# Graph network kernel: the dense rounds of three engines written out, and the last step's row stores one tile later

## The diff under test

`rounds` gets an argument `looped`, off by default: VectorE, ScalarE and TensorE get every dense round written out, and SyncE keeps its loop. In the last message step GpSimd's list has the stores of tile i-3 behind the loads of tile i+2, where it had those of tile i-2; the output rows get a third buffer, and VectorE's last step is written out as well, so that the buffer can be chosen by i % 3.

```diff
--- before.py
+++ after.py
@@ -48,8 +48,12 @@
         body(i, i % 2, i == n - 1)
 
 
-def rounds(eng, body, first, n):
-
+def rounds(eng, body, first, n, looped=False):
+
+    if not looped:
+        for r in range(first, n + 6):
+            body(r, r % LANES)
+        return
 
     steady = (n - LANES) // LANES
     for r in range(first, LANES):
@@ -292,7 +296,8 @@
         XB = HR
         Gs = carve(128, T)
         Qs = carve(128, T)
-        OB = carve(P, 2, J * D)
+        OB_pair = carve(P, 2, J * D)
+        OB = [OB_pair[:, 0, :], OB_pair[:, 1, :], sb("OB_third", [P, J * D])[:, :]]
         hot = carve(12, T).bitcast(bf16).rearrange("p (b t) -> p b t", b=2)
 
         banks = [bank(f"bank{i}") for i in range(8)]
@@ -422,7 +427,7 @@
         b_q = sem("b_q")
         b_q_turned = sem("b_q_turned")
         b_o = sem("b_o")
-        b_o_put = [sem(f"b_o_put{b}") for b in range(2)]
+        b_o_put = [sem(f"b_o_put{b}") for b in range(3)]
 
 
         A_STEPS = ("leaky", "same", "back", "carry", "max", "lift", "decay_arg", "weight_arg", "weighted", "sum_w", "sum_v")
@@ -548,7 +553,7 @@
                 if tile(r, 2) is not None:
                     store_pairs(r + 2, lane(2))
 
-            rounds(sp, dense_round, -2, NT)
+            rounds(sp, dense_round, -2, NT, looped=True)
 
 
             bcast = lambda ap: ap.partition_broadcast(128)
@@ -800,12 +805,13 @@
                                              bass.IndirectOffsetOnAxis(ap=idx[:, i * J + j:i * J + j + 1], axis=0),
                                              ).then_inc(b_rows_in[b], 16)
 
-                def put_rows(i, b):
-
+                def put_rows(i):
+
+                    b = i % 3
                     pool.wait_ge(b_o, i + 1)
                     for j in range(J):
                         p.indirect_dma_start(out, bass.IndirectOffsetOnAxis(ap=put_idx[:, i * J + j:i * J + j + 1], axis=0),
-                                             OB[:, b, j * D:(j + 1) * D], None, bounds_check=N - 1,
+                                             OB[b][:, j * D:(j + 1) * D], None, bounds_check=N - 1,
                                              oob_is_err=False).then_inc(b_o_put[b], 16)
 
                 def step(i, b, last):
@@ -813,8 +819,8 @@
                         fetch(i + 2, b)
                     if t < STEPS - 1:
                         step_own_low(pool, p, t, i)
-                    elif not (isinstance(i, int) and i < 2):
-                        put_rows(i - 2, b)
+                    elif i >= 3:
+                        put_rows(i - 3)
 
                 if t:
 
@@ -825,10 +831,10 @@
                 fetch(1, 1)
                 for i in range(ET):
                     step(i, i % 2, i == ET - 1)
-            put_rows(ET - 2, (ET - 2) % 2)
-            put_rows(ET - 1, (ET - 1) % 2)
-            for b, n in ((0, (ET + 1) // 2), (1, ET // 2)):
-                pool.wait_ge(b_o_put[b], 16 * J * n)
+            for i in range(ET - 3, ET):
+                put_rows(i)
+            for b in range(3):
+                pool.wait_ge(b_o_put[b], 16 * J * ((ET + 2 - b) // 3))
 
         @block.vector
         def _(dve):
@@ -1140,8 +1146,8 @@
                 def residual(i, b):
                     dve.wait_ge(b_q_turned, i + 1)
                     dve.wait_ge(b_x1_in[b], uses(i, b, MOVED) + MOVED)
-                    need(dve, b_o_put[b], uses(i, b, 16 * J))
-                    v.tensor_tensor(OB[:, b, :], XB[:, b, :], banks[6][0:P, :], ALU.add).then_inc(b_o, 1)
+                    need(dve, b_o_put[i % 3], i // 3 * 16 * J)
+                    v.tensor_tensor(OB[i % 3], XB[:, b, :], banks[6][0:P, :], ALU.add).then_inc(b_o, 1)
 
                 def step(i, b, last):
                     first = isinstance(i, int) and i == 0
@@ -1194,7 +1200,11 @@
                 sum_messages(0, 0)
                 mask(1, 1)
                 sum_lows(0, 0)
-                run(dve, step, ET, 3)
+                if t < STEPS - 1:
+                    run(dve, step, ET, 3)
+                else:
+                    for i in range(ET):
+                        step(i, i % 2, i == ET - 1)
             readout(ET - 1, (ET - 1) % 2)
             residual(ET - 1, (ET - 1) % 2)
```

## The computation

```python
def layer0(h, src, dst, W, a):                 # attention, 4 heads
    wh = (h @ W).reshape(n, 4, 32)
    e = leaky_relu(s_src[src] + s_dst[dst], 0.2)
    w = segment_softmax(e, dst)
    return segment_sum(w[:, :, None] * wh[src], dst, n)

def layer1(features, src, dst, etypes, ...):
    h = features
    for _ in range(3):
        t = einsum('nd,kod->kno', h, W_et) + b_et[:, None, :]
        a = segment_sum(t[etypes, src], dst, n)
        h = gru_cell(a, h, W_ih, b_ih, W_hh, b_hh)   # two products of 384 outputs, sigmoid, sigmoid, tanh
    gate = sigmoid(concatenate([h, features], axis=1) @ i_w.T + i_b)
    return gate * (h @ j_w.T + j_b)

x = x + layer0(relu(layernorm(x)), src, dst, W, a)
x = x + layer1(relu(layernorm(x)), src, dst, edge_type_4, ...)
```

## Baseline

| | |
|---|---|
| median of 3 runs | 2472.88 us |
| the profiled execution, its own time | 2472.57 us |
| its span in the trace | 2470.8 us |
| busy: TensorE (PE) | 2103.6 us, 85% |
| busy: VectorE (DVE) | 2008.9 us, 81% |
| busy: ScalarE (ACT) | 1416.4 us, 57% |
| busy: GpSimd (POOL) | 1715.1 us, 69% |
| mean granted TensorE clock | 0.913 of full speed |

### One profiled run, no edit

How to read it: one execution, slowest core, us unless ns; L and a number is a source line. 1 busy time by engine, 2 the same in 40 slices (tenths; PEclk the granted TensorE clock), 3 DMA queues, 4 the chain that set the end, 5 groups by cost and what they waited for, 6 DMA issues and landing times. The chain is left out here.

```text
span 2470.8 us, 36345 instructions
## 1 busy us (share of the span) xinstructions
PE 2103.6 (85%) x8234; PEld 1374.2 (56%) x8234; DVE 2008.9 (81%) x3789; ACT 1416.4 (57%) x2629; POOL 1715.1 (69%) x1586
## 2 busy tenths in 40 slices
PE   5999999999999999999666555499969996888887
PEld 3666666666666666666433333256645664555454
DVE  5988898898898898898588888599969995766665
ACT  4888888888888888888333233145533443222222
POOL 3766776776776776777788888378847773566665
PEclk8999999999999999999866666699989998999988
DMA  3575444444444444444344444222212222111221
GB/s 108 130 136 128 133 134 131 135 133 130 138 129 131 141 129 129 142 127 123 107 128 123 122 126 126 58 49 59 59 42 51 59 59 50 35 47 50 52 54 40
DMA packets 250622, 245.83 MB, mean 99 GB/s; under 512 B 66388, under 2 KB 190105, under 8 KB 250514
## 3 DMA queue, kind: packets, MB, share of 16 engines
q1 hardware_dynamic: 190265, 199.82, 29.0%
q0 software_dynamic: 59200, 44.60, 8.4%
q10 hardware_dynamic: 1048, 0.40, 0.1%
HBM read 84.79 MB, written 160.40 MB: 99 GB/s over the span
## 5 line engine op out<-in xcount | busy, mean ns | idle before, releaser
L713 POOL TENSOR_TENSOR arena<-arena 128x500 f32<-128x500 f32 x300 | 377.3, 1258 | 300.2 <-ACT arena L1213 297.1
L799 POOL DMA_INDIRECT work<-h_rows,h_idx x300 | 399.5, 1332 | 124.2 <-issue 89.4
L1213 ACT ACTIVATE arena<-bank,bias_g 128x500 f32<-128x500 f32 x600 | 375.2, 684 | 7.7 <-PE bank L1455 5.8
L1224 ACT ACTIVATE bank<-bank,bias_i 128x500 f32<-128x500 f32 x300 | 196.9, 656 | 172.5 <-DVE bank L875 172.5
L1572 PE MATMUL bank<-work,Wet 128*128 128x500 f32 x600 | 274.2, 601 | 18.4 <-DVE work L1117 18.4
L1449 PE MATMUL bank<-arena,Whh 128*128 128x500 f32 x600 | 270.2, 586 | 0.0
L875 DVE SCALAR_TENSOR_TENSOR bank<-bank,bias_h,arena 128x500 f32<-128x500 f32 x300 | 222.6, 742 | 53.5 <-issue 41.9
L1451 PE MATMUL bank<-parts,Whh_part 128*128 128x500 f32 x600 | 255.9, 427 | 10.9 <-ACT arena L1213 7.8
L1422 PEld LDWEIGHTS bank<-ident,arena 128*125 128x125 f32 x1200 | 171.6, 190 | 158.8 <-issue 147.3
L1455 PE MATMUL bank<-parts,Whh_part 128*128 128x500 f32 x600 | 239.1, 398 | 19.5 <-DVE parts L895 16.0
L885 DVE SCALAR_TENSOR_TENSOR bank<-arena,bank 128x500 f32<-128x500 f32 x300 | 203.8, 679 | 57.1 <-ACT bank L1224 56.8
(11 more groups left out here) (183 smaller groups left out, 5258.0 us busy)
## 6 DMA issues: line engine op xcount, KB each, us to landing
h_rows<-arena SPq DMA_DIRECT2D x100, 448.0 KB
h_rows<-arena SPq DMA_DIRECT2D x200, 224.0 KB
arena<-in_x SPq DMA_DIRECT2D x100, 224.0 KB
out<-arena SPq DMA_DIRECT2D x100, 224.0 KB
h_rows<-work SPq DMA_DIRECT2D x75, 224.0 KB
work<-slot_type SPq DMA_DIRECT2D x25, 250.0 KB, 4.3
work<-slot_dst SPq DMA_DIRECT2D x24, 250.5 KB, 3.7
x_rows<-work SPq DMA_DIRECT2D x25, 224.0 KB
```

Of the source, the lines that this page charges most:

```text
L713: p.tensor_tensor(Keep[:, s, :], Zg[:, s, :], state_of(t), ALU.mult).then_inc(d_keep[s], 1)
L799: p.indirect_dma_start(HG[:, b, j * D:(j + 1) * D], None, h_rows[t], bass.IndirectOffsetOnAxis(ap=idx[:, i * J + j:i * J + j + 1], axis=0) ...
L1213: a.activation(out_tile[:, s, :], part_bank[:, 0:T], ACT.Sigmoid, bias=bias).then_inc(done[s], 1)
```

## A guess before measuring

TensorE was taken to bound the dense rounds, with GpSimd's work limiting the last step's tile period. From 2472.9 us, 28 for loop returns and 34 for later stores were subtracted: 2411 us, range 2390 to 2443.

## Timing with the edit

The kernel now needs 3.5% less time.

The kernel takes 2386.24 us after the change (median of 5 runs, 2383.48 to 2390.52) beside 2473.05 us before (5 runs), a ratio of 0.9652 with a 95% interval of 0.9638 to 0.9665: 86.8 us less, where 62 had been forecast, and 4 us under the low end of the range. The sign and both mechanisms held, and both terms came out larger.

What follows compares the result with a forecast made beforehand.

Steps and rivals of the forecast that it cites:

- The sign: Whole kernel: faster than 2472.9 us by over 0.2%, chance 0.94; within 0.2% 0.03, slower 0.03.
- both mechanisms: Dense rounds: VectorE's loop returns hold TensorE; last message step: stores waiting for the residual delay fetches TensorE needs.
- both terms: Savings forecast: 28 us from the dense rounds' loop returns and 34 us from the last message step's later stores.
- TensorE is the limit of the dense rounds and the returns hold it: Dense rounds: TensorE is busy nearly all the time between returns; VectorE's late result at each of ten returns holds it.
- A return costs TensorE's loss, 3 us, and not VectorE's 4.2: Dense loop: each of ten returns gives back about 3 us, TensorE's loss; 28 us taken after some code loading.
- Loading the longer code costs little: Dense rounds written out: code still to be loaded takes only a little off the 30 us, leaving 28.
- the rival that code loading would stop TensorE every third round: Dense rounds: straight code on three engines stops TensorE 2.8 us 33 times, 92 us lost, 2537 us; slower given 0.03.
- In the last step the stores' wait delays a later fetch and so TensorE: Last message step: GpSimd waits 51.9 us for residuals before stores, fetches stand behind them, TensorE waits 42.1 us for rows.
- Of 2.1 us of waiting per tile 1.4 come back, 34 us: Last message step: later stores recover 1.4 us of TensorE's 2.1 us wait per tile on 24 tiles, 34 us.
- GpSimd's own 12 us of work hold the period at about 12.7: Last message step: GpSimd's work and issue, 12 us per tile of 14.5, keep the period from falling far under 12.7.
- VectorE's written-out last step counts as nothing: Last message step: writing out VectorE's step itself was counted as bringing no gain.

## Afterwards

### Why the prediction had the right sign and too small a size

**The main cause.** Two independent things make the 86.8 us. VectorE stood still for 4 us at each of ten returns of its dense loop, and every return was passed on to the round in full; writing out VectorE's rounds alone took 40.0 us off the kernel. And GpSimd's stores in the last message step waited for a residual (the last addition, which makes the rows that are stored) with the next fetches behind them; the change of that step alone took off 46.9 us, and with the third buffer and VectorE's written-out step, but without the later position of the stores, nothing (2478.82 against 2478.15 us).

**TensorE is the limit of the dense rounds and the returns hold it: right.** The looped and the written-out rounds take the same 11.1 us, and only the rounds with a return are longer.

**A return costs TensorE's loss, 3 us, and not VectorE's 4.2: wrong, and the first term that was mis-sized.** The forecast was 28 us, from about 3 us a return. The rounds with a return held 43.0 (154.0 us where ten plain ones take 111.0), 4.3 each, and VectorE's rounds alone written out took off 40.0 us. The 3 us were read as ten minus the busy time in a 10 us window. That reading loses on two sides. The window ended at 310 us, before what the return had delayed was over: the next 10 us have 9.32 us busy where plain ones have 9.85. And TensorE's busy time is of overlapping records: a matmul that starts every 0.23 us has a record of 0.39 to 0.49 us, so behind each wait some of the lost time is shown as busy. The Trainium skill says on its page "Trainium Kernel Development and Optimization", section "Performance Expectations", that matmul busy time is a bad measure of how close a kernel is to its limit, because matmuls are pipelined. This trace shows it misleading on the price of a stall too, with 2.8 us less busy in the window and 4.3 us more in the round. The right reading was the distance between the starts of one operation from round to round, which needs no busy time at all. And TensorE absorbed nothing of the stall: VectorE stood still 41.9 us in ten times and the rounds grew by 43.0. ScalarE's stalls passed on as fully: with 16 rounds in a pass of its loop it stood still 1.95, 0.74, 0.31 and 0.31 us at four returns, and the rounds grew by 2.1, 0.9, 0.4 and 0.4. That the engines wait for each other in a closed chain without slack is the reading that fits this.

**Loading the longer code costs little: right.** I had taken 2 us off for it; the plain rounds are 11.10 us in both, and the rival that code loading would stop TensorE every third round, 92 us lost, shows nowhere: of the first 95 periods after the change, 92 are 11.1 us and the others 11.3, 11.5 and 12.4. TensorE's and ScalarE's written-out rounds bring nothing either: with these two alone written out the ratio is 1.0009 (0.9999 to 1.0018).

**In the last step the stores' wait delays a later fetch and so TensorE: right.** GpSimd's 51.9 us of waiting for the residual in 20 tiles are 1.7 us in 22 tiles after, and TensorE's waits for fetched rows fell from 42.1 to 17.9 us in windows of about 290 and 280 us.

**Of 2.1 us of waiting per tile 1.4 come back, 34 us: wrong, the second term that was mis-sized.** It was 1.96 us per tile, 47.1 us over 24 tiles. The clock was left out of the sum. In ten of the tiles TensorE stood still for some 4.6 us and then ran at 0.50 of full speed, the level of 1.2 GHz, the clock staying there 6.8 us six times and 3.4 us four times; the granted clock of the step was 0.91 and is 0.99 after. TensorE's busy time for the same matmuls fell by 17.8 us, beside 29.2 us of idle time, 1.2 us per tile. So the idle part was even a little less than forecast.

**GpSimd's own 12 us of work hold the period at about 12.7: right for the second half alone.** The periods are about 11.3 us for the first eight tiles and mostly 12.3 to 13.2 behind them. The first three turns of GpSimd's list have loads and no stores, so it starts with a lead and uses it up: the last load of a tile starts 16.4 us ahead of TensorE's use of it at the sixth tile, 3.4 us ahead at the eleventh, and 3.3 to 4.1 from there on. A floor taken from the mean work per tile doesn't hold while such a lead lasts. In the second half GpSimd's calls stand back to back and TensorE waits a little for rows again.

**VectorE's written-out last step counts as nothing: right.** With it and the third buffer alone the kernel took 2478.82 us beside 2478.15, 0.7 us more, within the noise (ratio 0.9989 to 1.0008). The stall of 4.0 us in this step wasn't a return's; it was 4.9 us in the written-out list.

**What stays open.** Which loops stop their engine is open only in part. Where an instruction packet was loaded at the return, the engine stopped: VectorE with 307 or 605 instructions in its loop, ScalarE with 489. ScalarE with 249 and SyncE with 277 had their next instruction 0.2 to 0.3 us after the branch. Where between 277 and 307 the limit lies, and whether it is the same for each of these engines, no run shows. Nor does one show why TensorE's loop goes on after 0.06 us, with 830 records in it (376 matmuls, as many weight loads and 78 of its sequencer). What gave back 6.5 us in the two message steps between isn't settled either: in the eight traces this stretch is by and large longer where its clock is longer at the lower level, from 515.0 us with 47.8 to 523.0 us with 64.8, and what puts it there was not tested.

### What to carry to other kernels

Price a stall that recurs by the distance between the starts of one operation, in a round with it and a round without, and not by what another engine's busy time shows; then ask whether the engines around it form a closed chain. Look for an engine's stall also behind a wait that the profile puts down to another engine: if that engine had long been done, the stall is the waiting engine's own. When a wait on TensorE is taken away, look at the granted clock behind it and count the slowed matmuls as part of the gain. An engine with one ordered list that serves both loads and stores should have the loads that others wait for ahead of any store whose data may be late; one more buffer and one tile of delay were enough for 47 us here, and the rest of such a list sets the new floor only when its lead is spent.

### What the runs showed of the hardware

A return of VectorE's loop of 307 instructions stopped it for 4.0 us or more ten times out of ten, and one of 605 instructions four times out of four, also for 4.0. Code is loaded at it: this is the data queues' line of before for 301 to 305.2 us, the stall shown above. In that trace a packet of 8 KB starts 2.2 us behind the branch at each of the ten returns, and VectorE's next instruction comes 3.9 us behind the branch, 5.6 at the first.

```profile
q14 instruction: 1, 0.01, 0.5%
```

The Trainium skill says on its page "Runtime: NRT & Kernel Launch", section "Instruction fetch mechanics", that code is prefetched in sequence only, and that a taken branch out of the two blocks at hand stalls until the target is loaded. VectorE's ten stalls agree with it, and so do ScalarE's four with 489 instructions in its loop: a packet starts 1.0 to 1.4 us behind the branch, and the next instruction comes 2.8 to 4.4 us behind it. Only 0.3 to 1.95 us of that are idle time of the engine, which still had operations in hand. With 249 instructions ScalarE's next instruction came 0.2 us behind the branch, and no packet lay between.

Written-out code for three engines at once, with 0.49 of the transfer engines' time in use between 160 and 1180 us, stopped none of them visibly: the plain rounds last 11.10 us as in the loop. And each idle time of 4.6 to 4.8 us on TensorE was followed by 3.4 or 6.8 us at 1.2 GHz. The twelve waits of up to 1.8 us for rows after the change left the clock at 1.00 from 2185 to 2349 us, but the first one, of 1.6 us, did not: it ended at 2170.2 us, and the clock was at 0.50 from 2171.4 to 2174.8. This is the window 2160 to 2185 us of the kernel after:

```profile
2160.00:2185.00 25.00, 23.39 (x80) 14.07 (x79) 18.74 (x30) 7.46 (x12) 20.15 (x16) 0.93 0.20 51
```
